# tanh(softplus(x)) as sin(pi/2 - 2 arctan(sigmoid(-x))) in a graph network's edge and node stages

## What was changed

The second and third ScalarE pass of each mish become Arctan and Sin, with pi/2 as the bias of Sin and -2 as its scale. The constant tile that held 1e-18 holds pi/2. The copies of the edge and node stages that round to the high part become Identity in place of Copy. In the edge stage's step, both passes on U2 of group d-2 now stand at the step's start, both passes on U1 of group d+1 follow, and then the two sigmoids. The order on the other engines is as it was.

```diff
         def hi_part(i, d, k):
...
-            eng.activation(h_hi[:, k % 2, :], pt[:, k % 2, :], ACT.Copy).then_inc(hi_at, 1)
+            eng.activation(h_hi[:, k % 2, :], pt[:, k % 2, :], ACT.Identity).then_inc(hi_at, 1)
...
-        def ln(u, i, d, sig, done):
+        def arc(u, i, d, sig, done):
             eng.wait_ge(sig, grp(i, d) + 1)
-            eng.activation(u[:, d % 2, :], u[:, d % 2, :], ACT.Ln, bias=tiny[:, :]).then_inc(done, 1)
-
-        def tanh(u, i, d, ln, done):
-            eng.wait_ge(ln, grp(i, d) + 1)
-            eng.activation(u[:, d % 2, :], u[:, d % 2, :], ACT.Tanh, scale=-1.0).then_inc(done, 1)
+            eng.activation(u[:, d % 2, :], u[:, d % 2, :], ACT.Arctan).then_inc(done, 1)
+
+        def sine(u, i, d, arc, done):
+            eng.wait_ge(arc, grp(i, d) + 1)
+            eng.activation(u[:, d % 2, :], u[:, d % 2, :], ACT.Sin, bias=quarter[:, :], scale=-2.0)\
+                .then_inc(done, 1)
...
         def step(i, d, j):
-            if there(j, 1):
-                ln(U1, i, d + 1, sig1, ln1)
+            if there(j, -2):
+                arc(U2, i, d - 2, sig2, arc2)
             if there(j, 0):
                 hi_part(i, d, 1)
             if there(j, -2):
-                tanh(U2, i, d - 2, ln2, tanh2)
+                sine(U2, i, d - 2, arc2, sin2)
+            if there(j, 1):
+                arc(U1, i, d + 1, sig1, arc1)
             if there(j, 0):
                 hi_part(i, d, 2)
+            if there(j, 1):
+                sine(U1, i, d + 1, arc1, sin1)
             if there(j, -1):
                 sigmoid_2(i, d - 1)
-            if there(j, 1):
-                tanh(U1, i, d + 1, ln1, tanh1)
+            if there(j, 0):
+                hi_part(i, d, 3)
             if there(j, 2):
                 sigmoid_1(i, d + 2)
-            if there(j, 0):
-                hi_part(i, d, 3)
-            if there(j, -1):
-                ln(U2, i, d - 1, sig2, ln2)
             if there(j, 1):
                 hi_part(i, d + 1, 0)
...
-        eng.memset(tiny[:, :], TINY).then_inc(tiny_at, 1)
+        eng.memset(quarter[:, :], HALF_PI).then_inc(quarter_at, 1)
...  (node stage)
-                eng.activation(tiles_of(U, g), tiles_of(U, g), ACT.Ln, bias=tiny[:, :]).then_inc(l_at, 1)
+                eng.activation(tiles_of(U, g), tiles_of(U, g), ACT.Arctan).then_inc(l_at, 1)
                 eng.wait_ge(l_at, g + 1)
-                eng.activation(tiles_of(U, g), tiles_of(U, g), ACT.Tanh, scale=-1.0).then_inc(t_at, 1)
+                eng.activation(tiles_of(U, g), tiles_of(U, g), ACT.Sin, bias=quarter[:, :], scale=-2.0)\
+                    .then_inc(t_at, 1)
```

More of the change, by code:

```diff
@@ L53 @@
 HALF = 512 // (QT * NB)
-TINY = 1e-18
+HALF_PI = 1.5707963267948966
 EPS = 1e-5
@@ L849, in edge_mlp @@
     sig1 = sem(st, "sig1")
-    ln1 = sem(st, "ln1")
-    tanh1 = sem(st, "tanh1")
+    arc1 = sem(st, "arc1")
+    sin1 = sem(st, "sin1")
     hid = sem(st, "hid")
     sig2 = sem(st, "sig2")
[L854 to L857, removed]
+    quarter = sbuf(st, "quarter", [P, 1])
+    quarter_at = sem(st, "quarter_at")
+    arc2 = sem(st, "arc2")
+    sin2 = sem(st, "sin2")
     msg = sem(st, "msg")
@@ L1004, in act_program @@
     def act_program(eng, general):
-        eng.wait_ge(tiny_at, 1)
+        eng.wait_ge(quarter_at, 1)
         def sigmoid_1(i, d):
@@ L1033, in plain_step @@
                 sigmoid_1(i, d)
-                ln(U1, i, d, sig1, ln1)
-                tanh(U1, i, d, ln1, tanh1)
+                arc(U1, i, d, sig1, arc1)
+                sine(U1, i, d, arc1, sin1)
                 for k in range(TG):
@@ L1038, in plain_step @@
                 sigmoid_2(i, d)
-                ln(U2, i, d, sig2, ln2)
-                tanh(U2, i, d, ln2, tanh2)
+                arc(U2, i, d, sig2, arc2)
+                sine(U2, i, d, arc2, sin2)
         def step(i, d, j):
-            if there(j, 1):
-                ln(U1, i, d + 1, sig1, ln1)
+            if there(j, -2):
+                arc(U2, i, d - 2, sig2, arc2)
             if there(j, 0):
@@ L1090, in preactivation, with times @@
             eng.tensor_tensor(own, own, pz1[:, k % 2, :], ALU.add).then_inc(z1_at, 1)
-        def times(u, z, i, d, tanh, done):
-            eng.wait_ge(tanh, grp(i, d) + 1)
+        def times(u, z, i, d, sine, done):
+            eng.wait_ge(sine, grp(i, d) + 1)
             eng.tensor_tensor(u[:, d % 2, :], u[:, d % 2, :], z[:, d % 2, :], ALU.mult)\
@@ L1150, in plain_step @@
                     preactivation(i, d, k)
-                times(U1, X, i, d, tanh1, hid)
+                times(U1, X, i, d, sin1, hid)
                 for k in range(TG):
@@ L1154, in plain_step @@
                     second_preactivation(i, d, k)
-                times(U2, X2, i, d, tanh2, msg)
+                times(U2, X2, i, d, sin2, msg)
                 for k in range(TG):
@@ L1171, in step @@
             if there(j, -2):
-                times(U2, X2, i, d - 2, tanh2, msg)
+                times(U2, X2, i, d - 2, sin2, msg)
             if there(j, 2):
@@ L1180, in step @@
             if there(j, 1):
-                times(U1, X, i, d + 1, tanh1, hid)
+                times(U1, X, i, d + 1, sin1, hid)
             if there(j, 0):
@@ L1355, in node_mlp @@
     s_at = sem(st, "s_at")
-    tiny = sbuf(st, "tiny3", [NP, 1])
+    quarter = sbuf(st, "quarter3", [NP, 1])
     l_at = sem(st, "l_at")
@@ L1464, in input_high @@
                     for c0, source in ((0, h1t), (KC, aggt)):
-                        eng.activation(input_part(in_hi, t, c0), source[:, :, nodes], ACT.Copy)\
+                        eng.activation(input_part(in_hi, t, c0), source[:, :, nodes], ACT.Identity)\
                             .then_inc(in_hi_at, 1)
@@ L1470, in _ @@
                 eng.wait_ge(w3_in[c], 16)
-                eng.activation(w3_hi[:, 2 * c:2 * c + 2, :], raw[:, 2 * c:2 * c + 2, :], ACT.Copy)\
+                eng.activation(w3_hi[:, 2 * c:2 * c + 2, :], raw[:, 2 * c:2 * c + 2, :], ACT.Identity)\
                     .then_inc(w_hi_at, 1)
@@ L1475, in _ @@
             eng.wait_ge(w4_in, 16)
-            eng.activation(w4_hi[:, :, :], raw[:, 0:KC, :], ACT.Copy).then_inc(w_hi_at, 1)
+            eng.activation(w4_hi[:, :, :], raw[:, 0:KC, :], ACT.Identity).then_inc(w_hi_at, 1)
             input_high(3)
@@ L1496, in _ @@
                     eng.activation(ut_hi[:, t % 2, :].rearrange(view, c=KC)[:, :, 0:NP],
-                                   pt[:, t % 2, :].rearrange(view, c=KC)[:, :, 0:NP], ACT.Copy)\
+                                   pt[:, t % 2, :].rearrange(view, c=KC)[:, :, 0:NP], ACT.Identity)\
                         .then_inc(ut_at, 1)
@@ L1550, in normalise @@
                                              ALU.mult, ALU.add).then_inc(f3, 1)
-            eng.memset(tiny[:, :], TINY).then_inc(eps_at, 1)
+            eng.memset(quarter[:, :], HALF_PI).then_inc(eps_at, 1)
             eng.memset(eps[:, :], EPS).then_inc(eps_at, 1)
```

## The computation

```python
def mish(x):
    return x * jnp.tanh(jax.nn.softplus(x))
...
edge_feat = jnp.concatenate([x[src], x[dst], edge_attr], axis=-1)
h = mish(edge_feat @ W1 + b1)
messages = mish(h @ W2 + b2)
agg = jax.ops.segment_sum(messages, dst, num_segments=x.shape[0])
u = mish(jnp.concatenate([x, agg], axis=-1) @ W3 + b3)
out = u @ W4 + b4
y = x + out
...  # layer norm of y, with gamma and beta
```

## Baseline

| | before |
|---|---|
| time, median of 3 runs | 1564.76 us (1561.65 to 1564.84) |
| profiled execution: its own time | 1563.46 us |
| profiled execution: its span | 1561.6 us |
| TensorE matmul (PE) busy | 1380.9 us, 88% |
| TensorE weight load (PEld) busy | 1156.4 us, 74% |
| VectorE (DVE) busy | 1011.0 us, 65% |
| ScalarE (ACT) busy | 926.8 us, 59% |
| GpSimd (POOL) busy | 497.1 us, 32% |
| mean granted TensorE clock | 0.955 |

### Profiler output for the unedited kernel

How to read it: one execution, slowest core, us unless ns; L and a number is a source line. 1 busy time by engine, 2 the same in 40 slices (tenths; PEclk the granted TensorE clock), 3 DMA queues, 4 the chain that set the end, 5 groups by cost and what they waited for, 6 DMA issues and landing times. The chain is left out here.

```text
span 1561.6 us, 24123 instructions
## 1 busy us (share of the span) xinstructions
PE 1380.9 (88%) x7439; PEld 1156.4 (74%) x7439; DVE 1011.0 (65%) x1828; ACT 926.8 (59%) x811; POOL 497.1 (32%) x513
## 2 busy tenths in 40 slices
PE   2588888799899694899999999999999999995994
PEld 2577777577677473678888888888888888874773
DVE  4587777543344663677777777777777777762346
ACT  1300000233333232799999999999899999983662
POOL 0577777300000103333333333333333333202520
PEclk9899999899999796899999999999999999996997
DMA  9377777222222345322332332233232332203002
GB/s 208 90 206 203 207 206 205 80 75 75 65 76 74 116 132 155 96 87 85 94 100 86 87 92 85 85 92 100 82 90 84 90 90 86 59 1 109 1 0 66
DMA packets 70939, 157.01 MB, mean 101 GB/s; under 512 B 12998, under 2 KB 18758, under 8 KB 70894
## 3 DMA queue, kind: packets, MB, share of 16 engines
q0 software_dynamic: 26880, 88.10, 19.6%
q1 hardware_dynamic: 37414, 64.42, 13.9%
q10 hardware_dynamic: 6600, 3.95, 1.4%
HBM read 143.56 MB, written 12.87 MB: 100 GB/s over the span
## 5 line engine op out<-in xcount | busy, mean ns | idle before, releaser
L1213 POOL DMA_INDIRECT X<-xa_rows,src_idx x168 | 161.8, 963 | 550.8 <-DVE U L1094 431.7
L934 PE MATMUL pz<-w_hi,h_hi 128*128 128x512 f32 x672 | 273.2, 407 | 0.0
L543 ACT ACTIVATE g_hi<-G 128x625 fp32r x64 | 46.5, 727 | 368.1 <-PEq L550 217.7
L934 PE MATMUL pz<-w_hi,h_lo 128*128 128x512 f32 x672 | 263.7, 392 | 0.0
L934 PE MATMUL pz<-w_lo,h_hi 128*128 128x512 f32 x672 | 262.8, 391 | 0.0
L373 PE MATMUL l_ps<-S,rows 128*128 128x128 f32 x1344 | 188.3, 287 | 40.9 <-DMA rows<-h_rows,src_idx 20.2
L1094 DVE TENSOR_TENSOR U<-U,X 128x2048 f32<-128x2048 f32 x84 | 192.2, 2288 | 34.4 <-ACT U L1023 34.2
L373 PEld LDWEIGHTS l_ps<-S,rows 128*128 128x128 f32 x1344 | 165.5, 195 | 63.7 <-issue 40.1
L365 POOL DMA_INDIRECT rows<-h_rows,src_idx x168 | 163.2, 972 | 99.7 <-PEq L416 49.0
L941 PEld LDWEIGHTS pg<-one,U 128*128 128x128 f32 x1344 | 172.2, 197 | 17.6 <-DVE U L1094 6.4
L1099 DVE TENSOR_TENSOR h_lo<-pt,h_hi 128x512 fp32r<-128x512 f32 x168 | 115.7, 689 | 96.6 <-ACT h_hi L1029 76.3
(11 more groups left out here) (155 smaller groups left out, 2378.4 us busy)
## 6 DMA issues: line engine op xcount, KB each, us to landing
coef<-in_bases SPq DMA_DIRECT2D x64, 256.0 KB, 2.6
ea<-in_edge_attr SPq DMA_DIRECT2D x84, 128.0 KB, 2.6
wx<-xb_parts SPq DMA_DIRECT2D x168, 64.0 KB, 1.8
xb_parts<-parts_b SPq DMA_DIRECT2D x10, 448.0 KB
etype_b<-in_etype ACTq DMA_DIRECT2D x8, 336.0 KB, 12.2
rows<-h_rows,src_idx POOLq DMA_INDIRECT x168, 3.7
dst_b<-in_dst_e SPq DMA_DIRECT2D x42, 64.0 KB, 2.3
X<-xa_rows,src_idx POOLq DMA_INDIRECT x168, 3.7
```

The source lines that it names most:

```text
L934: mm = eng.matmul(pz2[:, k % 2, :], part[:, k % 2, c * P:(c + 1) * P], w[:, c, :], start=(n == 0), stop=(n == 3 * KC - 1))
L1213: eng.indirect_dma_start(X[:, s, k * D:(k + 1) * D], None, xa_rows, bass.IndirectOffsetOnAxis(ap=src_idx[:, t:t + 1], axis=0))\
```

## Measured

The edit saved 0.71% of the run time.

The changed kernel takes 1552.83 us (median of four runs, 1551.52 to 1554.15); the kernel before, in the same comparison, takes 1564.17 us (1561.65 to 1564.84). The ratio is 0.9929, 95% interval 0.9913 to 0.9945: about 11 us less. The profiled executions have spans of 1551.6 and 1561.6 us, 10.0 us apart, and it is these that the traces can split.

A forecast was written before the change was run, and what follows sets the result against it. TensorE was taken to bound the steady edge stage, so gains come only from node stage (3.8 us), drain (up to 2.6) and fill (1.3 to 2.6): about 8 us, 1556.8, pulled to 1556 us by a one-set case; range 1547 to 1562.

The forecast's parts named there:

- The number of loads: ScalarE's edge step: Arctan and Sin share a table set, Sigmoid needs another, so two loads a step for three, 1.283 us each.
- The forty steady steps give nothing.: Steady edge stage: one load less frees 1.28 us on ScalarE, which has spare time; TensorE's stream stays, so no gain.
- The fill: Start of the edge stage: one load less on an exposed chain, counted as 1.3 to 2.6 us gained.
- The drain: End of the edge stage: two exposed mishes each lose a load, up to 2 x 1.28 = 2.6 us gained.
- The node stage: Last three turns, with no matrix work to hide loads: one load less in each, 3 x 1.28 = 3.8 us gained.
- The sum: Whole kernel: edge-stage ends and node stage gain about 8 us, 1556.8 us; the one-set case pulls the forecast to 1556.
- one set might hold all three functions: Fill, drain and node stage: gain about doubled, some 15 us (1550 us); chance a quarter.
- The way to slower: Edge stage: Arctan alone in its set, four loads a step, 0.6 us above TensorE's step, 24 us over 40 steps: 1585 us.

## Looking back

### Why the prediction was nearly right in the time and wrong in where it came from

**The main cause.** The kernel became 11 us faster (10.0 us in the traces) because ScalarE has one table load of 1.28 us less in each step of the edge stage, where two mishes share three loads and now two, and in each turn of the node stage. X is the buffer into which GpSimd gathers a row for every edge, and it comes free only when VectorE's product for an earlier group's mish on U1 (the hidden layer's buffer) is done. In the steady edge steps the third load had made these gathers land just when they were needed. With it gone TensorE's weight loads wait 1.6 us for the sums on X in place of 7.7 us between 700 and 1340 us, and the steady stretch (TensorE's first products for group 6 to those for group 42) takes 656.0 us in place of 660.3 us. With the load alone taken away, in the old order of passes, it took 655.7 us; with the gathers taken away the kernels before and after took 654.5 and 654.4 us, so the gain there hangs on the gathers. The rest is 3.1 us in the node stage, which the change in the edge stage alone did not give (136.4 us, before 136.9, after 133.8), and 2.8 us in the fill, of which 1.1 us is shorter waits of TensorE and the rest its clock.

**The number of loads.** The prediction reckoned with two loads a step, Arctan and Sin in one set and Sigmoid in another. The two loads were right. What it did not see is that Arctan lies in Sigmoid's set as well, which changes no count here. The kernel before also shows why it had three: Tanh took a load behind Ln (at 910.00 us) and Sigmoid one behind that Tanh (914.66 us), yet the next Tanh ran behind Sigmoid without one (917.77 us). So Tanh lies in two sets, and it was the set taken for it behind Ln that cost the third load. Whether the old functions could have done with two loads was not tried.

**"The forty steady steps give nothing."** This is the step that failed. It was argued from a TensorE busy for 20.00 us of 20 and a ScalarE with 0.78 us to spare. But the windows join pipelined matmuls and pass over weight loads that wait 0.2 to 0.3 us, and a ScalarE with time to spare still decides when U1's product is ready, hence when the gathers start. The steady steps gave 4.3 us. Of these, 2.3 us came where one gather instruction was issued 1.9 us late in both kernels: TensorE waited 2.2 us before and 1.4 us after, and before it then ran 4.1 us at a granted clock of 0.58. The other 2.0 us were in the small waits.

**The fill.** Predicted 1.3 to 2.6 us for one load less. From TensorE's first products for group 1 to those for group 6 it gave 2.8 us, but only part of that is the change: TensorE was idle there for 14.6 us in place of 15.7 us, and it was busy for 51.9 us at a mean granted clock of 0.84 in place of 53.6 us at 0.82. The same edge stage in the run with the edge stage's change alone gave 1.9 us (idle 14.2 us), and the load alone in the old order gave none (idle 14.9 us, clock 0.80). So the waits gave 0.8 to 1.5 us, somewhat less than predicted, and the difference of the fills is as much the clock's as the load's.

**The drain.** Predicted up to 2.6 us, a load in each of two exposed mishes; counted from TensorE's first products for the last group it gave 0.1 us (82.0 to 81.9 us). ScalarE did gain: its last pass started 65.0 us after those products in place of 67.4 us. But VectorE's last product with U2, at 1405.00 us, waited no longer for ScalarE, whose pass had ended at 1402.95 us, but for VectorE's window sums of the group before. These waited for 32 products of TensorE, which took 7.01 us at a granted clock of 0.50, where before they took 5.99 us at 0.60. Even at before's duration the drain would have given about 1.2 us, by estimate (0.14 + 1.02). With the gathers cut from both kernels, where these products took 7.01 us in both, it gave 0.45 us.

**The node stage.** Predicted 3.8 us, one load in each of three exposed turns; measured 3.1 us. The last two turns gave their load: 1.3 and 1.1 us. The first of the three gave 0.3 us: its product, and VectorE's next sum Z behind it, came 1.3 us earlier, but ScalarE could take up the next turn only after copying the transposes that TensorE makes behind its next products, and after the loads of Sqrt and Sigmoid. The other 0.4 us came ahead of these turns.

**The sum.** Predicted 8 us for two loads and a forecast of 1556 us, measured 1552.8 us. The terms that it had gave 2.8 + 0.1 + 3.1 = 6.0 us; the term that it set to nothing gave 4.3 us; and 0.35 us went the other way before the edge stage began. That 1556 us came so near is in part luck: a drain that gave nearly nothing was more than made up by steady steps that were not in the sum. The sum's last stage is also loose: three parts of 1556.8 us and one of 1550 us make 1555.1 us. That one set might hold all three functions is refuted: Sin and Sigmoid stand a load apart.

**The way to slower.** It was four loads a step, priced at 0.6 us a step over 40 steps and 1585 us; its own terms give 1564.8 + 24 = 1589 us. The functions do not force four loads, but the new functions in the old order have exactly these, and took 1645.7 us: a step of 20.5 us in place of 18.3. The price was too low by a factor of three to four, because it took ScalarE's busy time for its step and left out the waits between ScalarE, VectorE and TensorE that turn in a ring.

### What to carry to other kernels

A busy bar of 100% on a pipelined engine is no proof that it never waits: ask for the waits of its weight loads, and for what had to be free before the transfer that they wait for could start. An engine with time to spare can still set the time through a buffer that it frees late. When functions are swapped, count the loads along the order in which the passes stand: the same functions gave 1552.8 us in one order and 1645.7 us in another. And when a span is split into stretches, set the marks on the engine that sets the pace: marks on ScalarE, whose passes had moved by 1.1 to 1.5 us within the step, put 1.1 us of gain into a drain that had given 0.1 us.

### What the runs showed of the hardware

TensorE's clock fell after some gaps and not after others. In the kernel before, the gap of 2.17 us at the late gather was followed by a granted clock of 0.58 over the next 4.1 us; in the kernel after, the gap of 1.42 us at the same gather left it at 1.00. From the windows, before:

```profile
1109.50:1113.40 3.90, 3.90 (x22) 3.33 (x22) 1.86 (x5) 3.87 (x4) 3.25 (x5) 1.00 0.61 154
1115.50:1119.60 4.10, 4.02 (x15) 3.39 (x16) 4.04 (x8) 2.36 (x3) 0.00 (x0) 0.58 0.12 30
...
1405.00:1411.30 6.30, 5.99 (x32) 5.88 (x32) 1.33 (x9) 6.24 (x5) 0.00 (x0) 0.60 0.01 4
```

After:

```profile
1111.30:1115.40 4.10, 4.07 (x22) 3.40 (x23) 4.04 (x7) 4.01 (x4) 0.00 (x0) 1.00 0.13 32
...
1397.40:1404.50 7.10, 7.01 (x32) 6.90 (x32) 1.22 (x7) 5.49 (x4) 0.00 (x0) 0.50 0.02 5
```

The last line of each shows 32 small products at the end of the edge stage, after a gap of 3.03 us. In the kernel after, the clock is 0.50, its lower level of 1.2 GHz; in the kernel before, behind a gap of the same 3.03 us, it was 0.60 on average. The same products took 7.01 us with the load alone taken away and in both kernels without gathers, and 6.56 us of TensorE's time in the kernel with no loads: the 5.99 us of the kernel before is the shortest of them.

A load of 1.28 us cost ScalarE 1.28 us wherever it stood, but TensorE anything from nothing to 1.3 us: 95 us of loads taken out of the steady steps of the kernel after gave 0.2 us.

One gather instruction of 168, the 114th, was issued 2.19 us after the end of the one before it in place of 0.30 us, in all six traces with gathers. What causes it was not tried.
